# Earlier slot facts, top-2 from the logits, f32r combinations and a later output copy in a sparse mixture-of-experts kernel

## The diff under test

- POOL no longer clears tiles 2 and 3 of `w1_got` at the start; ACT clears them in the routing stage, after the two `limit` activations.
- Both `take_info` run ahead of the logits. DVE copies `slot_info` and works out `token_no` and `inactive` before it waits for the logits.
- The best two are taken from the logits themselves. `chosen` is "logit equals best k", one operation for both; `max_index` and the exponentials ahead of it are gone. The exponential of the two best (now 4 columns) is made later and is used only for the gates.
- The rank test was `rank + base <= CAP`, times `chosen`; it is now `rank < limit * chosen`, where `limit * chosen` is made before the rank is there.
- The two `chan` maxima stand apart, the second after `routes`. `has` and `off_has` move to POOL. Of the three columns of `ev_info`, two are written after the lanes of experts 0 and 1.
- combine(0), (1) and (2) use a rounded part `y_hi` (ACT) and a rest `y_lo` (DVE), both of type f32r: four f32r matmuls in place of two fp32 ones. combine(3) stays in fp32.
- SP issues w2[0] to w2[5] before it waits for the gathers, then w2[6] and w2[7], and the copy of `x` to the output last.
- Two more fault checks per slot (`ties`: is exactly one expert equal to best k).

The diff, cut to its core:

```diff
 # SP
-                if e == E // 2:
+                if e == E - 2:
                     for d in range(D):
                         sp.wait_ge(w1_in[d], 16)
                 sp.dma_start(w2_sb[:, e, :, :], ...).then_inc(w2_in[e], 16)
-                if e == E // 2 - 1:
-                    for g in range(XG):
-                        sp.wait_ge(x_in[g], 16)
-                    sp.dma_start(out_tiles, x_sb[:, :, :]).then_inc(copied, 16)
+            for g in range(XG):
+                sp.wait_ge(x_in[g], 16)
+            sp.dma_start(out_tiles, x_sb[:, :, :]).then_inc(copied, 16)
 # POOL
-            for d in range(2, D):
-                g.memset(w1_got[:, d, :], 0.0).then_inc(far_clear, 1)
...
+            pool.wait_ge(chan_set, ST)
+            g.tensor_scalar(has[:, :, :], chan[:, :, 0:JE], 0.0, None, ALU.is_gt).then_inc(has_set, 1)
+            pool.wait_ge(has_set, 1)
+            g.tensor_tensor(off_has[...], has[...], offset[...], ALU.mult).then_inc(off_set, 1)
 # PE
-            take_info(0)
+            for t in range(ST):
+                take_info(t)
...
+                if d == 0:
+                    pe.wait_ge(ev_info_set, MI)
...
             def combine(d):
                 pe.wait_ge(paired, d + 1)
+                if d == D - 1:
+                    ...  # fp32, as before
+                else:
+                    pe.wait_ge(y_hi_set, d + 1)
+                    pe.wait_ge(y_lo_set, d + 1)
+                    for t in range(ST):
+                        nc.tensor.matmul(OUT[t], to_out[:, d, t * P:(t + 1) * P], y_hi[:, d % 2, :], ...)
+                        nc.tensor.matmul(OUT[t], to_out[:, d, t * P:(t + 1) * P], y_lo[:, d % 2, :], ...)
 # ACT
-            act.wait_ge(shift_set, 1)
-            nc.scalar.activation(expo[:, :, :], shifted[:, :, :], ACT.Exp).then_inc(exps, 1)
-            act.wait_ge(inactive_set, 2)
+            act.wait_ge(inactive_set, 3)
             for t in range(ST):
-                nc.scalar.activation(base[:, t, :], first_two[:, :], ACT.Identity, scale=inactive, bias=unused)
+                nc.scalar.activation(limit[:, t, :], first_two[:, :], ACT.Identity, scale=inactive, bias=room_left)
+            clear_got(2)
+            clear_got(3)
+            act.wait_ge(shift_set, 1)
+            nc.scalar.activation(expo[:, :, :], shifted[:, :, :], ACT.Exp).then_inc(exps, 1)
...
             for d in range(D):
                 gelu(d)
+                if d >= 1:
+                    round_y(d - 1)      # y_hi = y, rounded
 # DVE
+            dve.wait_ge(logits, 1)
             for t in range(ST):
-                loose(v.max(best[:, t, :], expo[:, t, :]))
+                loose(v.max(best[:, t, :], logit_s[:, t, :]))
...
+            def rest_y(d):
+                dve.wait_ge(y_hi_set, d + 1)
+                v.tensor_tensor(y_lo[:, d % 2, :], y[:, d % 2, :], y_hi[:, d % 2, :], ALU.subtract).then_inc(y_lo_set, 1)
```

More of the change, by code:

```diff
@@ L131, in adaln_ffn_kernel @@
         unused = sb("unused", [P, ST])
-        base = sb("base", [P, ST, TOP_K * E])
-        rank_s = sb("rank_s", [P, ST, TOP_K * E])
+        room_left = sb("room_left", [P, ST])
+        limit = sb("limit", [P, ST, TOP_K * E])
+        limit_c = sb("limit_c", [P, ST, TOP_K * E])
+        ties = sb("ties", [P, ST, TOP_K])
         kept = sb("kept", [P, ST, TOP_K * E])
@@ L163, in adaln_ffn_kernel @@
         y = rate[:, 0, :, :]
+        y_hi = sb("y_hi", [PAIRS, 2, H], F32R)
+        y_lo = sb("y_lo", [PAIRS, 2, H], F32R)
         pairs = sb("pairs", [PAIRS, D, PI])
@@ L660, in combine @@
                 pe.wait_ge(paired, d + 1)
[L661 to L664, removed]
+                if d == D - 1:
+                    pe.wait_ge(y_set, d + 1)
+                    for t in range(ST):
+                        nc.tensor.matmul(OUT[t], to_out[:, d, t * P:(t + 1) * P].bitcast(F32), y[:, d % 2, :],
+                                         start=False, stop=True).then_inc(combined, 1)
+                else:
+                    pe.wait_ge(y_hi_set, d + 1)
+                    pe.wait_ge(y_lo_set, d + 1)
+                    for t in range(ST):
+                        nc.tensor.matmul(OUT[t], to_out[:, d, t * P:(t + 1) * P], y_hi[:, d % 2, :], start=(d == 0), stop=False)
+                        nc.tensor.matmul(OUT[t], to_out[:, d, t * P:(t + 1) * P], y_lo[:, d % 2, :],
+                                         start=False, stop=False).then_inc(combined, 1)
             for d in range(D):
@@ L771, in _ @@
             nc.scalar.copy(spikesT[:, 0, :], slotsT_ps[0]).then_inc(spikesT_out, 1)
+            act.wait_ge(inactive_set, 3)
+            for t in range(ST):
+                nc.scalar.activation(limit[:, t, :], first_two[:, :], ACT.Identity, scale=inactive[:, t:t + 1],
+                                     bias=room_left[:, t:t + 1]).then_inc(limit_set, 1)
+            clear_got(2)
+            clear_got(3)
             act.wait_ge(shift_set, 1)
             nc.scalar.activation(expo[:, :, :], shifted[:, :, :], ACT.Exp).then_inc(exps, 1)
-            act.wait_ge(inactive_set, 2)
-            for t in range(ST):
-                nc.scalar.activation(base[:, t, :], first_two[:, :], ACT.Identity, scale=inactive[:, t:t + 1],
-                                     bias=unused[:, t:t + 1]).then_inc(base_set, 1)
             act.wait_ge(warmed, 1)
@@ L930, in _ @@
[L930 to L937, removed]
+            v.tensor_tensor(chosen[:, :, :].rearrange("p t (k e) -> p t k e", k=TOP_K),
+                            logit_s.unsqueeze(2).to_broadcast([P, ST, TOP_K, E]),
+                            best[:, :, 0:TOP_K].unsqueeze(3).to_broadcast([P, ST, TOP_K, E]), ALU.is_equal).then_inc(chose, 1)
@@ new lines, in list_channels @@
+            def list_channels(t):
+                v.max(chan[:, t, :], keyed_ps[t]).then_inc(chan_set, 1)
+            dve.wait_ge(limit_set, ST)
+            dve.wait_ge(chose, 1)
+            loose(v.tensor_tensor(limit_c[:, :, :], limit[:, :, :], chosen[:, :, :], ALU.mult))
+            dve.wait_ge(keyed_mm, 1)
+            list_channels(0)
+            dve.wait_ge(ranked, 1)
+            dve.wait_ge(vec, steps[0])
+            link(v.tensor_tensor(kept[:, :, :], rank_ps_s, limit_c[:, :, :], ALU.is_lt))
@@ L978, in take_y @@
                 v.tensor_scalar(y[:, d % 2, :], Y[d % 2], pair_gate[:, d:d + 1], None, ALU.mult).then_inc(y_set, 1)
+            def rest_y(d):
+                dve.wait_ge(y_hi_set, d + 1)
+                v.tensor_tensor(y_lo[:, d % 2, :], y[:, d % 2, :], y_hi[:, d % 2, :], ALU.subtract).then_inc(y_lo_set, 1)
             make_lanes(0)
             make_lanes(1)
+            dve.wait_ge(off_set, 1)
+            dve.wait_ge(vec, steps[0])
+            v.tensor_tensor(ev_info[:, :, :, :, 2], per_expert(has[:, :, :]), per_event(pair_at[:, :, :]), ALU.mult).then_inc(ev_info_set, 1)
+            v.tensor_tensor(ev_info[:, :, :, :, 1], off_has[:, :, :, :], per_event(routed[:, :, 0:E]), ALU.mult).then_inc(ev_info_set, 1)
             make_lanes(2)
@@ L985, in _ @@
             loose(v.tensor_copy(places[:, :, :], place_ps))
+            v.tensor_tensor(shifted[:, :, :], best[:, :, 0:TOP_K], best[:, :, 0].unsqueeze(2).to_broadcast([P, ST, TOP_K]),
+                            ALU.subtract).then_inc(shift_set, 1)
             pair_events(0)
```

81 lines of the change are left out of this document (40 added, 41 removed).

## The computation

```python
rates  = relu(x) * 0.001                       # x is [32, 64, 256]
c      = state[:, None, :] + cumsum(rates, axis=1)
spikes = (floor(c) - floor(previous c)) / 0.001  # 0 or 1000, nearly all 0
logits = spikes_flat @ router_w.T
top_v, top_i = top_k(softmax(logits), 2); top_v /= top_v.sum(-1)
for k in range(2):
    pos  = rank of the token among those that chose expert top_i[:, k]
    keep = pos < C
    h    = gelu(expert_in @ w1[e]);  y = h @ w2[e]
    out += y[token] * top_v[:, k] * keep
return x + out
```

## The kernel as it stood

| | us |
|---|---|
| runs (3) | 72.02, 72.16, 72.26 |
| the profiled execution | 71.76 |
| its span | 70.0 |
| PE busy | 54.5 (78%) |
| DVE busy | 37.6 (54%) |
| ACT busy | 22.9 (33%) |
| POOL busy | 19.5 (28%) |
| data moved | 14.82 MB, 212 GB/s over the span |

### Its profile

One profiled execution on the slowest core, in us unless ns is written; L12 is line 12 of the kernel. 1 busy time (PEld: TensorE's weight loads), 2 busy tenths in 40 slices (PEclk: granted clock), 3 DMA queues, 4 the chain that ended last, 5 costly groups with the idle time before them and its releaser, 6 DMA issues.

```text
span 70.0 us, 1283 instructions
## 1 busy us (share of the span) xinstructions
PE 54.5 (78%) x435; PEld 33.6 (48%) x435; DVE 37.6 (54%) x167; ACT 22.9 (33%) x55; POOL 19.5 (28%) x55
## 2 busy tenths in 40 slices
PE   3947992799949982259969999999999999995000
PEld 1303340444516581135429668976696654662000
DVE  0493399788599849998789925960310020025000
ACT  0699144067581027997002300660024000000000
POOL 5899679000000700004766820000000000000730
PEclk9999999999999999555699999999999999999996
DMA  0599999999999993000177960799999930000130
GB/s 0 166 360 294 363 348 349 349 334 347 349 347 376 388 381 117 0 0 0 31 192 255 321 232 14 176 382 315 368 354 342 350 123 0 0 0 0 30 101 9
DMA packets 13545, 14.82 MB, mean 212 GB/s; under 512 B 652, under 2 KB 13046, under 8 KB 13536
## 3 DMA queue, kind: packets, MB, share of 16 engines
q1 hardware_dynamic: 12608, 12.62, 55.6%
q0 software_dynamic: 816, 2.01, 9.2%
q10 hardware_dynamic: 112, 0.07, 0.4%
HBM read 13.08 MB, written 2.36 MB: 220 GB/s over the span
## 4 chain that ended last, share of the span: by engine, by line
PE 27%; DMA 26%; DVE 14%; issue 10%; ACT 6%; POOL 6%; SPq 4%; ACTq 2%; POOLq 0%; DVEq 0%
DMA w_sb<-in_L_ffn_w_dram 18%; DMA w_got<-in_L_ffn_w_dram,w_index 8%; PE bank L495 8%; PE bank L546 6%; PE bank L654 5%; DVE rate L837 4%; SPq L346 4%; POOL out_dram L470 3%; ACT w_got L737 3%; POOL w_got L451 3%; PE bank L663 2%; PE bank L501 2%; ACT L737 2%; PE bank L512 2%; ACTq L733 1%
## 5 line engine op out<-in xcount | busy, mean ns | idle before, releaser
L654 PE MATMUL bank<-w_sb,spare_sb 128*64 128x256 f32 x128 | 15.3, 383 | 0.1
L654 PEld LDWEIGHTS bank<-w_sb,spare_sb 128*64 128x64 f32 x128 | 9.0, 137 | 5.3 <-DMA w_sb<-in_L_ffn_w_dram 0.6
L767 ACT ACTIVATE spare_sb<-bank 128x512 f32<-128x512 f32 x8 | 4.8, 597 | 16.0 <-PE bank L638 16.0
L495 PE MATMUL bank<-rate,cum_seq 128*128 128x512 f32 x16 | 8.5, 611 | 1.8 <-DVE rate L837 1.7
L482 PE MATMUL bank<-ones_b 128*128 128x512 bf16 x23 | 8.8, 522 | 1.1 <-POOL ones_b L374 1.1
L978 DVE TENSOR_SCALAR rate<-bank,pair_gate 128x256 f32<-128x256 f32 x4 | 1.9, 484 | 14.0 <-PE bank L654 14.0
L470 POOL DMA_INDIRECT out_dram<-floors,out_index x2 | 2.0, 1010 | 24.6 <-DVE floors L1056 24.3
L754 ACT ACTIVATE spikes<-bank 128x256 bf16<-128x256 f32 x16 | 6.0, 379 | 7.3 <-PE bank L512 7.1
L638 PE MATMUL bank<-ev_pair,w_got 128*128 128x128 f32 x64 | 7.8, 278 | 0.6 <-DMA w_got<-in_L_ffn_w_dram,w_index 0.6
L638 PEld LDWEIGHTS bank<-ev_pair,w_got 128*128 128x128 f32 x64 | 7.5, 192 | 1.2 <-DMA w_got<-in_L_ffn_w_dram,w_index 1.1
L876 DVE TENSOR_SCALAR floors<-bank 128x512 bf16<-128x512 f32 x8 | 5.5, 689 | 3.4 <-PE bank L501 3.1
(11 more groups left out here) (171 smaller groups left out, 74.4 us busy)
## 6 DMA issues: line engine op xcount, KB each, us to landing
w_sb<-in_L_ffn_w_dram SPq DMA_DIRECT2D x8, 1024.0 KB, 11.0
x_sb<-in_x_dram SPq DMA_DIRECT2D x8, 256.0 KB, 4.8
out_dram<-x_sb SPq DMA_DIRECT2D x1, 2048.0 KB, 14.3
cond<-in_cond_dram ACTq DMA_DIRECT2D x2, 32.0 KB, 2.2
w_got<-in_L_ffn_w_dram,w_index POOLq DMA_INDIRECT x4, 5.8
cond<-in_cond_dram SPq DMA_DIRECT2D x1, 32.0 KB, 2.0
x_rows<-in_x_dram,out_index POOLq DMA_INDIRECT x2, 3.7
out_dram<-floors,out_index POOLq DMA_INDIRECT x2, 3.0
```

Source lines behind the costliest of these rows:

```text
L495: nc.tensor.matmul(CUM[g % 4][:, 0:GW], cum_seq[:, :], rate[:, g % RING, :, :].rearrange("p j c -> p (j c)"), start=True, stop=False)
L654: mm = nc.tensor.matmul(Y[d % 2][at, :], hT[:, d % 2, f, at], w2_sb[:, 2 * d + side, f, :], start=(f == 0), stop=(f == FC - 1))
L767: nc.scalar.activation(hT[:, d % 2, half * CH:(half + 1) * CH, :].rearrange("p f n -> p (f n)"), HID[d % 2][half][:, 0:CH * PAIRS], ACT.Ge ...
```

## Measured

The kernel now needs 6.8% less time.

| | before | after |
|---|---|---|
| median of all runs (range, number) | 72.21 us (72.02 to 73.17, 4) | 67.27 us (67.16 to 68.86, 4) |
| the profiled execution | 71.76 | 67.18 |
| its span | 70.0 | 65.5 |

The ratio of after to before is 0.932, 95% interval 0.928 to 0.935. The forecast was 68.1 us, 67.1 to 69.4. In the profiles, 4.58 us went; the 4.94 us between the medians are more because the execution profiled before lies 0.45 us under its median and the one after 0.09 us. Some executions of every kernel here run in a slower state, mostly 1 to 2 us longer: the medians are of all runs, the ratios of the fast ones alone.

A forecast was written before the change was run, and what follows sets the result against it. No single engine was taken to bound the kernel, but a relay of steps across engines. The terms -1.77 - 0.5 - 0.6 - 0.75 - 0.35 = -3.97 us gave 67.8 (profiled) or 68.2 (median); forecast 68.1 us, range 67.1 to 69.4.

The forecast's parts named there:

- The hole: DVE's rate at 9.89 us, slowed beside POOL's clears: without them PE resumes at 10.85 instead of 12.62, -1.77 us.
- nothing holds it: Early end for DVE's rate, at 10.32 us, if the gather's issue does not hold it; PE could then go on at 10.76.
- Routing, first leg: Routing up to `routed`: complete near 28.15 us against 29.14, -1.0 us.
- Last leg: Routing from the places on PE to the first index input: 2.0 us for 1.64, +0.4, plus 0.1 for collision.
- the collision: POOL's two small routing operations may collide with DVE's lanes: nothing to about 0.3 us, taken as 0.1.
- ACT's queue: Table load and range check now follow the exponential: slack before the first gelu shrinks from 5.2 to about 0.1 us, no cost.
- the rival: ACT is late for the first gelu by 0.5 to 1 us: 68.6 to 69.1 us, chance 0.15.
- w2: PE's 0.59 us wait for the last w2 block goes, with six of eight blocks in before the gathers: -0.6 us.
- combine(0) and (1): On PE's path, four f32r matmuls at 0.57 us replace fp32 at about 0.95 a combine: -0.75 us together.
- The tail: At the end combine(3) starts at 62.50, bound by `take_y(3)`, where it started near 62.86: -0.35 us.
- The copy: Copy of x, last in SP's queue: issued at some 43 us, lands by 57, POOL asks after 60, no cost.
- a late clock: Rival: PE's clock comes back late, the dense stage runs at 1.2 GHz, 73.9 us, chance 0.03.

The follow-up runs named there:

- e3: The changed kernel with all four combinations as two fp32 matmuls, without y_hi and y_lo: 69.03 us, ratio 0.955.
- e12: The changed kernel with the last two ev_info columns written ahead of the first four lanes: 68.67 us, ratio 0.936.
- e9: The changed kernel with 11 instead of 8 filler matmuls at the start: 67.41 us.
- e4: The changed kernel with SP's old order (four w2 blocks, the copy, the wait for the gathers, four w2 blocks): 69.04 us, ratio 0.959.
- e8: The changed kernel without the copy of x to the output and without the waits for it: 67.95 us, ratio 0.930.
- e2: The changed kernel with one clear (tile 3) back on POOL, the other still on ACT: 68.50 us, ratio 0.944.
- e1: The changed kernel with both clears back on POOL behind the dummy gather, and off ACT: 70.65 us, ratio 0.985.
- e6: The changed kernel with both clears on POOL, but later, behind its to_slot map: 67.80 us, ratio 0.937.
- e5: The changed kernel with clears on POOL, fp32 combinations and old queue order, so the kernel before with the new routing alone: 72.21 us.
- e7: The changed kernel with DVE's first channel maximum taken before the wait for ACT's limits: 68.47 us.

## Afterwards

### Why the prediction was right

- **The hole,** -1.77: measured -1.85 at PE's fourth cumulation, -1.97 over S1. The end of the range "nothing holds it" (10.76) was the true one, not the 10.85 that I took: "the rate was already late before the first clear began" was a true reading, but under an issue with no clear behind it the rate is not held (0.42 us here, 0.43 in e3). Who began first did not decide: the rate had begun 0.54 us ahead of the first clear's recorded start and was held all the same.
- **Routing, first leg,** -1.0: 4.09 us from the spikes' copy to `routed` (24.88 to 28.97) became 2.97, -1.12; how much of it each routing edit gave was not run. **Last leg,** +0.5 with the collision: from `routed` to the first index input 2.30 us became 2.59, +0.29. From `pair_at` on I had laid out 2.1 us in place of 1.64, and it took 1.78 (26.70 to 28.48): the first lane came after 0.16 us in place of 0.25, the two writes took 0.27 for 0.36, and the twelve matmuls 0.50 for 0.65, while the lanes took 0.79 for 0.71. Ahead of `pair_at` stand 0.15 us that I had not counted, as the second `chan` maximum now lies there. POOL's `off_has` (26.83, 0.27 us) lies over the first lane, which takes 0.34 us; in e12, where `off_has` comes ahead of the lanes, each takes 0.25. So the collision costs 0.09 us, the 0.1 that I took. Together -0.83 for -0.5, inside the bounds.
- **ACT's queue,** nothing, with 0.1 us of slack: the slack was 0.61 us. The exponential came 0.89 us after the first map, and the check ended at 34.78. The same gap was 0.23 us in e9, whose gather flew 5.33 us for 5.72, so the rival was not far, and the size of the slack is in part luck.
- **w2,** -0.6: -0.78. The last projection went from 4.45 to 3.67 us. The wait was 0.59 of that; the other 0.19 came and went with it in e4 too (0.56 of wait, 0.75 in S4), and what they are the traces don't say.
- **combine(0) and (1),** -0.75: -0.77. One f32r matmul of 256 columns takes 0.12 us from start to start in the chain, the bf16 row's price.
- **The tail,** -0.35: -0.14, the one term clearly mis-sized. From the start of combine(2) to the first sum, 1.67 us became 1.53. My term was 0.95 us for combine(2) less the 0.60 after which `y` would be ready. `y` was ready after 0.60 (58.33), but combine(2) took 0.75 us (57.73 to 58.48) where four times 0.12 would be 0.48, as its first matmul takes 0.31 in the chain, and combine(3) began behind it: 0.15 of the term. The other 0.06 is the way from combine(3)'s start to the sum, 0.78 us for the 0.72 that half of the old row leaves.
- **The copy,** nothing: it was issued at 41.45 (predicted 43), landed at 55.15, and was asked for at 59.7. e8 confirms it.
- **The rivals:** no rate on DVE takes over 0.43 us, so the hole is gone; f32r has the bf16 row's price; ACT was in time. As for a late clock, it was at half from 26 to past 32 us and full at 33, ahead of the first hidden half at 34.2, as the windows of the changed kernel show (columns as in the earlier trace rows):

```profile
26.00:26.50 0.50, 0.38 (x8) 0.29 (x8) 0.47 (x3) 0.50 (x1) 0.01 (x1) 0.50 1.26 385
32.00:32.50 0.50, 0.50 (x3) 0.19 (x2) 0.50 (x5) 0.50 (x1) 0.28 (x1) 0.50 0.39 131
33.00:33.50 0.50, 0.50 (x8) 0.16 (x4) 0.32 (x3) 0.50 (x1) 0.50 (x1) 1.00 0.85 213
```

Seen at the mark of the first output sum, the prediction said 59.6 and it was 59.26. The prediction's terms sum to -3.97. Measured they sum to -4.49 (-1.97, -0.83, -0.78, -0.77, -0.14); the gather's flight in S3 gave back 0.16, and behind the first output sum another 0.25 went: together the 4.58 of the profiles. Nothing in the prediction stood for those last two; the first is within what the flight varies by, the second (6.21 for 6.46) varies by as much between executions of the same code (6.20 in e3 to 6.45 in e2).

### What to carry to other kernels

Read what POOL does in the same microsecond before costing a DVE operation that takes several times its usual length; a clear that only fills idle time on POOL can stop the engine that everybody waits for, and the same clear some microseconds later can be free. When parts of a change meet at one transfer, as the last w2 block here, work out when it lands and when it is needed from a common mark, as two numbers, instead of adding the edits' gains. And where whole runs spread by more than the effect, cut the spans at marks and compare the stretches.

### What the hardware showed that I had not expected

- DVE was held under a gather's issue when a clear was queued behind it, and not without: 1.19 us against 0.43 for the same rate at the same time (e2, e3).
- Two clears in a row hold DVE's rate through both in e1 (2.53 us), but in e6 a 2-column operation is done when the first ends (24.52, 24.50).
- The time from the first index input to the first hidden half, over the same gather code, lay between 5.33 (e9) and 6.16 us (e5).
- In e5, e6 and e7 three 512-column filler matmuls, after PE had been idle for 0.93 to 1.13 us, took 1.46 us, and in the other profiles, some with as long a gap, 0.82, though the granted clock reads 1.00 from 5 to 7 us in all of them. In e7, e6 and e5 S1 then began 1.3 to 1.5 us later.
